# Head outputs and their row sums laid out by transfers, with values interleaved with ones, in a decoder layer with two attentions

## The chip, the cores and the metric

The kernel runs on one core of one Trainium2 chip. The metric is the device time of one execution in microseconds (us). The profile is of one execution of the same program. Its times count from the start of its span. PE is TensorE, DVE is VectorE, ACT is ScalarE, POOL is GpSimd, SP is SyncE (here it only issues transfers).

## What is computed

A pre-norm decoder layer over 32 sequences of 256 tokens with 256 features, in float32:

```python
x = x + self_attention(layernorm(x))     # 16 query heads, 4 key/value heads of 16, rope, causal
x = x + cross_attention(layernorm(x), ctx, mask)   # 16 heads of 16
x = x + ffn(layernorm(x))                # 256 -> 1024 -> 256, relu, rounded to an 8-bit float
```

In both attentions, what concerns us is the end of it:

```python
w = softmax(scores)                              # exp(s - max) / sum
out = einsum('bhqk,bkhd->bqhd', w, v).reshape(b, s, 256)
return out @ Wout + bout
```

## The kernel before

**Tiling.** Two sequences (512 tokens) are one group; 16 groups are worked through by a body with index i, which runs once for the first group, 14 times in a loop, and once for the last, and after it comes an end part for the last cross attention and ffn. One round of the loop is a software pipeline over three groups. On PE its instructions stand in a fixed order, written by hand, and so on every other engine; engines wait for each other only by semaphores. In order of PE a round has these stages, by the names used below:

- E2: the exponentials and the product with the values of the cross attention of group i-1 (`attend(st, 1, i-1, ...)`), 16 score tiles of 128 x 1024
- S1: the first computation of the self attention's scores (12 tiles), from which DVE takes the row maxima, with v2, k2 and out2 in between
- E1: the scores of self attention again, now shifted by the maxima, their exponentials, and the product with the values (`attend(st, 0, i, ...)`), 12 tiles
- M: the middle: ffn tiles, the turned input of group i+1 (xnT1), its latent projection (qa), the projection out1 of self attention, q1, k1, v1, the second norm, and q2
- S2: the first scores of the cross attention (16 tiles), with row maxima on DVE and the ffn between them.

**The end of an attention.** Four units (u = 0 to 3; sequence u // 2, eight heads each) per attention. The product with the values (`times_v`, L1174) is transposed: the values of a head are 16 columns beside 16 columns of ones (V1, V2), so that a unit's result in PSUM (o_ps, 128 partitions x 512) has, for each of four heads, 16 partitions with the output and 16 partitions that all hold the sum. Then:

- `unit_out` (L557): ACT copies o_ps to o_sb (two buffers)
- `unit_turn` (L1178): PE turns o_sb back, four transposes of 128 x 128, into a bank of PSUM (small), tokens on partitions
- `normalise` (L762): DVE takes the reciprocal of the 16 sums of each token, and multiplies 256 outputs of each token by them, into o
- `heads_turned` (L1222): PE turns o again, features on partitions, four transposes for each of two halves (at L997)
- `turns`: ACT copies the two banks to oT (self attention; the memory of q2f) or inT (cross attention)
- `tokens`: PE multiplies by wout or wo2.

`normalise` for units 0 and 1 of the cross attention stands in DVE's order after the masking of tiles 9 and 13 of E2 (`bound`, L776: DVE bounds the exponentials of three tiles in four, L781); units 2 and 3 after the row maxima of tiles 1 and 4 of S1. For self attention, units 0 to 3 stand after the parts of k2 and around the copies of xnT3, the normalised input of group i+1 (xn1), and ahead of the copies of xnT1 into inT, for which the latent projection waits.

**The SP queue.** Keys and queries are split into bfloat16 parts, and SP lays these parts out as stacks with 96 rows (`put_part`, `put_query2`). It issues in a fixed order: in a round x_in, the maxima of cross attention (`put_neg`), the two of self attention, k2 parts 1 to 3 (3, 2 and 1 transfers of 256 KB), `swap_pairs`, the q2 parts, the context, and the parts of q1 and k1 with the other put_neg between. A wait ahead of a transfer holds up all that stand behind it.

Of the kernel before, what the change touches and what calls it, by code (L numbers as in the profile page):

```python
# [23 lines left out]
GB = 2  # L24
# [20 lines left out]
def body_users(prev, nxt):  # L45


    def p(*names):
        return list(names) if prev else []

    def n(*names):
        return list(names) if nxt else []

    return (["k2_0"] + p("m2T_1", "o2t0", "o2t1", "o2t2", "o2t3")
            + ["v2_0", "k2_1"] + p("oT2_0", "oT2_1") + ["m1T_0"] + p("out2_0", "out2_1")
            + ["v2_1", "m1T_1", "o1t0", "o1t1"] + p("xnT3_0", "xnT3_1") + ["o1t2"] + p("h0") + ["o1t3"]
            + n("xnT1_0", "xnT1_1") + ["oT1_0", "oT1_1"] + n("qa") + ["out1_0", "out1_1"]
            + n("q0", "q1") + p("h1") + n("k", "v_0", "v_1") + ["xnT2_0", "xnT2_1"] + p("h2") + ["q2_0", "q2_1"]
            + p("h3", "h4", "h5", "h6", "h7") + ["m2T_0"] + p("ffn0", "ffn1"))


END_USERS = (["m2T_1", "o2t0", "o2t1", "o2t2", "oT2_0", "o2t3", "out2_0", "oT2_1", "out2_1", "xnT3_0", "xnT3_1"]
# [46 lines left out]
def layer(nc, d):  # L109
# [9 lines left out]
    with ExitStack() as stack:  # L119
# [65 lines left out]
        oT = q2f[:, :, :, :].rearrange("p b c q -> p (b c q)").rearrange("p (c t) -> p c t", c=NC)  # L185
# [24 lines left out]
        rsum = sb("rsum", [128, 2, 2, 8])  # L210
        o = sb("o", [128, NBLK, DM])
# [36 lines left out]
        rsum_ready = [sem(f"rsum_ready{n}") for n in range(2)]  # L248
# [47 lines left out]
        def _(sp):  # L296
# [28 lines left out]

            sp.dma_start(x_in[:, :, :], x_v[0]).then_inc(x_loaded, 16)
# [50 lines left out]
            put_neg(END, 1, 1)  # L377
            for r in range(2):
# [7 lines left out]
        def _(pool):  # L386
# [6 lines left out]
            G.memset(V1[:, :, :, HD:32], 1.0).then_inc(made, 1)  # L393
            G.memset(V2[:, :, :, HD:32], 1.0).then_inc(made, 1)
# [124 lines left out]
        def _(act):  # L519
# [33 lines left out]
            def exponentials(st, a, g, with_keys=False):  # L553
# [53 lines left out]
            def values1(st):  # L607
                for r in range(2):
# [4 lines left out]
                    A.activation(V1[:, 2 * r:2 * r + 2, :, 0:HD],  # L613
# [31 lines left out]
            def body(i, prev, nxt):  # L645
# [6 lines left out]
                if prev:  # L652
                    turns(st, "oT2_", inT)
# [4 lines left out]
                turns(st, "oT1_", oT)  # L658
# [34 lines left out]
            for b in range(GB):  # L693
                bk = END.bank(f"oT2_{b}")
                act.wait_ge(small_full[bk], END.this(f"oT2_{b}"))
                bank, free = small[bk], small_free[bk]
                A.activation(inT[:, :, SEQ * b:SEQ * b + SEQ], bank[:, :].rearrange("p (c q) -> p c q", c=NC),
                             ACT.Copy).then_inc(free, 1)
# [7 lines left out]
        def _(dve):  # L706
# [55 lines left out]
            def normalise(st, a, u, g):  # L762

                bk = st.bank(f"o{a + 1}t{u}")
                dve.wait_ge(small_full[bk], st.this(f"o{a + 1}t{u}"))
                bank, free = small[bk], small_free[bk]
                s = bank[:, :].rearrange("p (k h n) -> p k h n", k=2, n=32)
                b, gp = u // 2, u % 2
                V.reciprocal(rsum[:, u % 2, :, :], s[:, :, :, HD]).then_inc(rsum_ready[a], 1)
                dve.wait_ge(rsum_ready[a], UNITS * g + u + 1)  # L770
                out = o[:, 2 * b:2 * b + 2, 128 * gp:128 * gp + 128].rearrange("p k (h n) -> p k h n", n=HD)
                V.tensor_tensor(out, s[:, :, :, 0:HD],
                                rsum[:, u % 2, :, :].unsqueeze(3).broadcast_to([128, 2, 8, HD]),
                                ALU.mult).then_inc(free, 1)
# [65 lines left out]
            def values2(st, r):  # L840
# [3 lines left out]
                for k in range(2):  # L844
                    last = V.tensor_tensor(V2[:, 2 * r + k, :, 0:HD],
# [43 lines left out]
            def cross_bounds(st, g):  # L889
                for t in range(N2):  # L890
                    if bounded(1, t) is not None:
                        bound(g, t)
                    if t in (9, 13):
                        normalise(st, 1, t // 5 - 1, g)

            def body(i, prev, nxt):
# [5 lines left out]
                for t in range(N1):  # L902
                    row_max(0, i, t)
                    if prev and t in (1, 4):
                        normalise(st, 1, 2 if t == 1 else 3, i - 1)
# [24 lines left out]
                normalise(st, 0, 0, i)  # L930
                third("k2", i)
                normalise(st, 0, 1, i)
# [4 lines left out]
                normalise(st, 0, 2, i)  # L937
                normalise(st, 0, 3, i)
# [26 lines left out]
            for u in range(2, UNITS):  # L965
                normalise(END, 1, u, NG - 1)
# [16 lines left out]
        def _(pe):  # L983
# [194 lines left out]
            def unit_turn(st, a, g, u):  # L1178

                bk = st.bank(f"o{a + 1}t{u}")  # L1180
                pe.wait_ge(small_free[bk], st.before(f"o{a + 1}t{u}"))
                bank, filled = small[bk], small_full[bk]
                ob, o_before = o_bank(a, g, u)
                pe.wait_ge(o_free[ob], o_before + 1)
                for k in range(2):
                    for gg in range(2):
                        last = T.transpose(bank[:, 256 * k + 128 * gg:256 * k + 128 * gg + 128],
                                           o_sb[:, u % 2, SEQ * gg + 128 * k:SEQ * gg + 128 * k + 128], ident[:, :])
                last.then_inc(filled, 1)

            def attend(st, a, g, at_end):
# [3 lines left out]
                for t in range(n + LAG):  # L1195
# [22 lines left out]
                    u = (t - LAG - 2) // TPU[a] - 1  # L1218
                    if t == TPU[a] * (u + 1) + LAG + 2 and 0 <= u < UNITS - 1:
                        unit_turn(st, a, g, u)  # L1220

            def heads_turned(st, a):  # L1222
                if st.bank(f"o{a + 1}t3") != st.bank(f"oT{a + 1}_0"):
                    pe.wait_ge(small_free[st.bank(f"o{a + 1}t3")], st.this(f"o{a + 1}t3"))
                for c in range(NC):
                    turned(st, f"oT{a + 1}_{c}", o, c)
# [91 lines left out]
            def body(i, prev, nxt):  # L1318
# [13 lines left out]
                if prev:  # L1332
                    unit_turn(st, 1, i - 1, 3)
# [9 lines left out]
                if prev:  # L1343
                    heads_turned(st, 1)
# [3 lines left out]
                if prev:  # L1348
                    copied(st, "oT2_")
                    tokens(st, "out2", inT, wo2, 0, 0)  # L1350
                self_scores(i, [11])
                if prev:
                    tokens(st, "out2", inT, wo2, 0, 1)
                    tokens(st, "out2", inT, wo2, 1)
# [5 lines left out]
                unit_turn(st, 0, i, 3)  # L1360
# [55 lines left out]
            for b in range(GB):  # L1416
                if b == 1:
                    unit_turn(END, 1, NG - 1, 3)
                    pe.wait_ge(small_free[END.bank("oT2_0")], END.this("oT2_0"))
                    tokens(END, "out2", inT, wo2, 0)  # L1420
                name = f"oT2_{b}"
                for u in range(2 * b, 2 * b + 2):
                    pe.wait_ge(small_free[END.bank(f"o2t{u}")], END.this(f"o2t{u}"))
                bk = END.bank(name)
                pe.wait_ge(small_free[bk], END.before(name))
                bank, filled = small[bk], small_full[bk]
                for c in range(NC):
                    for k in range(2):
                        last = T.transpose(bank[:, SEQ * c + 128 * k:SEQ * c + 128 * k + 128],
                                           o[:, 2 * b + k, 128 * c:128 * c + 128], ident[:, :])  # L1430
                last.then_inc(filled, 1)
            pe.wait_ge(small_free[END.bank("oT2_1")], END.this("oT2_1"))
            tokens(END, "out2", inT, wo2, 1)
# [68 lines left out]
```

## Time and profile before

| | |
|---|---|
| median of 3 runs | 1978.36 us (1977.97 to 1979.83) |
| the profiled execution | 1985.14 us, its span 1983.5 us |
| a round of the loop | 117.47 us (779.60 to 897.07 is the one that is read here) |
| PE busy | 1792.5 us, 90% of the span |
| DVE, ACT, POOL busy | 1391.6, 865.7, 643.4 us |
| mean granted clock of PE | 0.98 |

Busy time of a matmul includes its overlap with the next. A share over the whole span is a mean over stages with different limits, so the stages are read one by one.

### The profile page before, as it was taken

What the parts mean: (1) busy time and instruction counts of PE and PEld (TensorE: products, weight loads), DVE (VectorE), ACT (ScalarE), POOL (GpSimd) and SP (SyncE); (2) the same over time, 40 slices, a digit from 0 to 9 for tenths busy, and PEclk for the clock granted to TensorE, in tenths of its full rate; (3) what the DMA queues carried; (4) which work ended last, traced back from release to release, by engine and by line L of the source; (5) the groups of instructions that cost most, each with busy time, mean ns of one, the idle gap of its engine ahead of it and who ended that gap; (6) DMA issues with size and microseconds to landing.
All of it is one profiled execution on the core that took longest, in us unless ns stands there. A gap on an engine that the chain in (4) does not pass through costs nothing.

```text
span 1983.5 us, 33931 instructions
## 1 busy us (share of the span) xinstructions
PE 1792.5 (90%) x12542; PEld 1036.3 (52%) x12542; DVE 1391.6 (70%) x2192; ACT 865.7 (44%) x1320; POOL 643.4 (32%) x698
## 2 busy tenths in 40 slices
PE   2879999999989999899999989999899999989897
PEld 1545555555545555555555545555555555545554
DVE  4668585785858768585885858768585786858662
ACT  3325344443444335344443544345344543544343
POOL 3241414324151251414324151252415324151300
PEclk9979999999999999999999999999999999999998
DMA  6370543725245270543725245270543725154230
GB/s 166 46 104 12 82 62 46 104 32 78 41 65 85 33 105 20 81 62 46 104 33 81 37 67 82 33 113 14 80 60 46 104 33 84 35 70 70 34 44 11
DMA packets 86606, 124.08 MB, mean 63 GB/s; under 512 B 10481, under 2 KB 53938, under 8 KB 86322
## 3 DMA queue, kind: packets, MB, share of 16 engines
q1 hardware_dynamic: 83650, 115.26, 41.5%
q0 software_dynamic: 2160, 7.87, 1.0%
q10 hardware_dynamic: 768, 0.57, 0.1%
q8 instruction: 19, 0.31, 0.1%
q14 instruction: 9, 0.07, 0.0%
HBM read 21.42 MB, written 8.39 MB: 15 GB/s over the span
## 4 chain that ended last, share of the span: by engine, by line
PE 56%; issue 19%; DVE 12%; POOL 6%; DMA 3%; ACT 2%; SPq 0%; POOLq 0%; ACTq 0%; DVEq 0%
PE small L1013 9%; PE o_ps L1174 7%; PE small L1237 6%; DVE negmax L746 5%; PE score L1139 5%; PE score L1096 5%; PE score L1101 4%; POOL P L469 3%; PE score L1066 3%; PE small L1268 3%; DVE xn L732 2%; DMA Q<-negT 2%; PE small L1284 2%; DVE negparts L757 2%; PE small L997 2%
## 5 line engine op out<-in xcount | busy, mean ns | idle before, releaser
L746 DVE TENSOR_REDUCE negmax<-score 128x4 f32<-128x1024 f32 (+1 forms) x448 | 538.8, 1222 | 124.9 <-PE score L1101 83.2
L570 ACT ACTIVATE P<-score 128x1024 f32<-128x1024 f32 x448 | 447.8, 1025 | 178.7 <-PE score L1116 105.1
L1174 PE MATMUL o_ps<-P,V 128*32 128x256 f32 (+1 forms) x4096 | 283.3, 363 | 25.1 <-POOL P L469 19.8
L781 DVE TENSOR_TENSOR P<-P,cross_bound 128x1024 f32<-128x1024 f32 x192 | 226.5, 1221 | 56.7 <-ACT P L570 50.8
L468 POOL TENSOR_TENSOR carrier<-minus_half 128x1 f32<-128x1 f32 x160 | 56.1, 351 | 644.4 <-ACT P L570 640.2
L1013 PE MATMUL small<-xnT,w 128*128 128x512 f32 x392 | 204.7, 665 | 5.2 <-ACT inT L527 2.7
L1096 PE MATMUL score<-K,Q 96*128 96x256 bf16 x1024 | 155.9, 274 | 56.3 <-issue 32.3
L1174 PEld LDWEIGHTS o_ps<-P,V 128*32 128x32 f32 x4096 | 86.4, 108 | 164.6 <-issue 72.8
L1139 PE MATMUL score<-Q,K 99*128 99x256 bf16 x1024 | 155.8, 275 | 7.5 <-DVE negmax L746 7.4
L408 POOL TENSOR_TENSOR rstd<-vareps,minus_half 128x4 f32<-128x4 f32 x48 | 55.0, 1146 | 307.3 <-DVE vareps L727 307.3
L1101 PE MATMUL score<-cross_q,identb 128*128 128x512 bf16 x512 | 154.2, 382 | 0.0
L1096 PEld LDWEIGHTS score<-K,Q 96*128 96x128 bf16 x1024 | 93.8, 98 | 109.9 <-DVE negmax L746 47.5
L587 ACT ACTIVATE carrier<-minus_half 128x1 f32<-128x1 f32 x128 | 25.7, 201 | 261.6 <-PE small L1268 134.2
L1139 PEld LDWEIGHTS score<-Q,K 99*128 99x128 bf16 x1024 | 84.9, 98 | 94.6 <-issue 61.3
L1013 PEld LDWEIGHTS small<-xnT,w 128*128 128x128 f32 x392 | 74.8, 207 | 100.6 <-issue 62.3
L469 POOL TENSOR_SCALAR_AFFINE_SELECT P<-P 128x512 f32<-128x512 f32 (+1 forms) x160 | 123.5, 772 | 0.0
L832 DVE SCALAR_TENSOR_TENSOR q2f<-small,bq,q2p 128x256 f32<-128x256 f32 x64 | 28.0, 479 | 133.2 <-ACT q2p L597 133.2
L563 ACT ACTIVATE o_sb<-o_ps 128x512 f32<-128x512 f32 x128 | 75.9, 593 | 100.9 <-PE o_ps L1174 100.9
L732 DVE TENSOR_SCALAR xn<-x,moments,rstd 128x256 f32<-128x256 f32 x128 | 78.8, 676 | 36.5 <-POOL rstd L408 36.5
L538 ACT ACTIVATE k2f<-small,bk 128x512 f32<-128x512 f32 x32 | 22.0, 688 | 150.0 <-PE small L1013 150.0
L1116 PE MATMUL score<-Q,K 99*128 99x512 bf16 x256 | 74.3, 382 | 14.0 <-DMA Q<-negT 12.2
L997 PE MATMUL small<-ident,xn 128*128 128x128 f32 x384 | 59.1, 294 | 30.7 <-DVE xn L732 23.2
(141 smaller groups left out, 3034.4 us busy)
## 6 DMA issues: line engine op xcount, KB each, us to landing
Q<-q1p SPq DMA_DIRECT2D x96, 256.0 KB, 7.5
K<-k2p SPq DMA_DIRECT2D x96, 256.0 KB, 8.0
Q<-q2p SPq DMA_DIRECT2D x192, 128.0 KB, 5.0
x_in<-in_x SPq DMA_DIRECT2D x16, 512.0 KB, 7.8
ctxT<-in_ctx SPq DMA_DIRECT2D x16, 512.0 KB, 7.7
k2f<-q1f SPq DMA_DIRECT2D x32, 256.0 KB, 3.5
out_y<-x POOLq DMA_DIRECT2D x15, 512.0 KB, 4.8
K<-k1p SPq DMA_DIRECT2D x96, 64.0 KB, 7.3
```

Of the source, the lines that this page charges most:

```text
L469: G.affine_select(out=p, in_=p, compare_op=ALU.is_ge, fill=0.0, base=0, pattern=[[0, heads], [1, 128]], channel_multiplier=-1).then_inc(pr ...
L570: A.activation(P[:, t % 4, :], score[b][:, :, :], ACT.Exp, scale=SCALE).then_inc(score_free[b], 1)
L732: last = V.tensor_scalar((xn1 if n == 0 else xn)[:, k, :], src[:, k, :], moments[:, k, 0:1], rstd[:, k:k + 1], ALU.subtract, ALU.mult)
L746: V.tensor_reduce(negmax[:, k, h:h + 1024 // w], s.rearrange("p (h w) -> p h w", w=w), AX.X, ALU.max, negate=True).then_inc(score_free[b], 1)
L781: V.tensor_tensor(p, p, cross_bound[:, t % 2, :].unsqueeze(1).broadcast_to([128, 4, SEQ]), ALU.min).then_inc(probs_masked[1], 1)
L997: last = T.transpose(bank[:, 128 * k:128 * k + 128], src[:, k, 128 * c:128 * c + 128], ident[:, :])
L1013: last = T.matmul(bank[0:rows, :], w[:, c, cols], src[:, c, :], start=c == 0, stop=c == NC - 1)
L1096: T.matmul(score[n][:, c, SEQ * j:SEQ * j + SEQ], Q2[0:KROWS, b, h, 128 * (k % 2):128 * (k % 2) + 128], K2[0:KROWS, h, SEQ * b:SEQ * b + S ...
L1101: last = T.matmul(score[n][:, c, :], identb[:, :], again(cross_q[:, k % 2, :], 2), start=False, stop=True, skip_group_check=True)
L1139: last = T.matmul(score[n][:, c, SEQ * j:SEQ * j + SEQ], K2[:, h, SEQ * b + 128 * kb:SEQ * b + 128 * kb + 128], Q2[:, b, h, :], start=j == ...
L1174: last = T.matmul(o_ps[ob][32 * j:32 * j + 32, SEQ * gg + q0:SEQ * gg + SEQ], v, p, start=s == 0, stop=end, tile_position=(0, 32 * j), ski ...
L1237: last = T.matmul(bank[:, DM * k:DM * k + DM], src[:, c, at:at + 128], w[:, c, :], start=c == 0, stop=c == NC - 1)
```

## The change

The 16 values of a head and 16 ones alternate in V1 and V2, so that in o_ps outputs stand on even partitions and sums on odd ones. `unit_turn`, `heads_turned` and the copies of their banks are gone. In their place, for each unit, SP issues four transfers of 64 partitions x 256 elements (64 KB): the even partitions of o_sb to oT (now a buffer of its own) and the odd ones to o_div (the memory of q2f), each for two halves. DVE then takes the reciprocal of o_div (128 x 256 for a unit) and multiplies oT by it in place; both are in SBUF. PE's projections out1 and out2 read oT and wait for o_ready. ACT's `unit_out` waits for the transfers of the unit two before it. The places of `normalise` in DVE's order stay. In SP's order the units of cross attention come after put_neg(1, 1), and those of self attention before and between the parts of k2 and ahead of `swap_pairs`.

```diff
-            + ["v2_1", "m1T_1", "o1t0", "o1t1"] + p("xnT3_0", "xnT3_1") + ["o1t2"] + p("h0") + ["o1t3"]
-            + n("xnT1_0", "xnT1_1") + ["oT1_0", "oT1_1"] + n("qa") + ["out1_0", "out1_1"]
+            + ["v2_1", "m1T_1"] + p("xnT3_0", "xnT3_1") + p("h0")
+            + n("xnT1_0", "xnT1_1") + n("qa") + ["out1_0", "out1_1"]
...
-        oT = q2f[:, :, :, :].rearrange("p b c q -> p (b c q)").rearrange("p (c t) -> p c t", c=NC)
+        o_div = q2f[:, :, :, :].rearrange("p b c q -> p (b c q)").rearrange("p (c t) -> p c t", c=NC)
...
+            def move_heads(a, u, g):
+
+                b, gp = u // 2, u % 2
+                at = slice(SEQ * b, SEQ * b + SEQ)
+                ob, before = o_bank(a, g, u)
+                sp.wait_ge(o_free[ob], before + 1)
+                for gg in range(2):
+                    rows, cols = slice(64 * gg, 64 * gg + 64), slice(SEQ * gg, SEQ * gg + SEQ)
+                    sp.dma_start(oT[rows, gp, at], o_sb[0:128:2, u % 2, cols]).then_inc(o_moved[a][u], 16)
+                    sp.dma_start(o_div[rows, gp, at], o_sb[1:128:2, u % 2, cols]).then_inc(o_moved[a][u], 16)
...
                 if prev:
                     put_neg(st, 1, 1)
+                    for u in range(UNITS):
+                        move_heads(1, u, i - 1)
                 for b in range(GB):
                     put_neg(st, 0, b)
-                for n in range(3):
-                    put_part("k2", n, i)
+                for u in range(UNITS):
+                    move_heads(0, u, i)
+                    if u < 3:
+                        put_part("k2", u, i)
...
-            G.memset(V1[:, :, :, HD:32], 1.0).then_inc(made, 1)
+            G.memset(V1[:, :, :, 1:32:2], 1.0).then_inc(made, 1)
...
                     if u >= 2:
-                        name = f"o{a + 1}t{u - 2}"
-                        act.wait_ge(small_full[st.bank(name)], st.before(name) + 1)
+                        act.wait_ge(o_moved[a][u - 2], 64 * (g + 1))
+                    elif a == 1:
+                        act.wait_ge(o_moved[0][u + 2], 64 * (g + 1))
+                    elif positive(g):
+                        act.wait_ge(o_moved[1][u + 2], 64 * g)
+                        act.wait_ge(small_full[st.bank("out2_1")], st.this("out2_1"))
                     A.activation(o_sb[:, u % 2, :], o_ps[b][:, :], ACT.Copy).then_inc(o_free[b], 1)
...
-                V.reciprocal(rsum[:, u % 2, :, :], s[:, :, :, HD]).then_inc(rsum_ready[a], 1)
...
+                dve.wait_ge(o_moved[a][u], 64 * (g + 1))
+                chain(V.reciprocal(o_div[:, gp, at], o_div[:, gp, at]), inverse_ready[a], UNITS * g + u + 1)
+                V.tensor_tensor(oT[:, gp, at], oT[:, gp, at], o_div[:, gp, at], ALU.mult).then_inc(o_ready[a], 1)
...
-                unit_turn(st, 0, i, 3)
...
-                heads_turned(st, 0)
                 if nxt:
                     latent(st)
-                copied(st, "oT1_")
                 for r in range(2):
+                    pe.wait_ge(o_ready[0], UNITS * i + 2 * r + 2)
                     tokens(st, "out1", oT, wout, r)
```

## Rows read from the trace of the kernel before

**Rows 1.** The page: busy time of each engine.

```profile
PE 1792.5 (90%) x12542; PEld 1036.3 (52%) x12542; DVE 1391.6 (70%) x2192; ACT 865.7 (44%) x1320; POOL 643.4 (32%) x698
```

**Rows 2.** Busy us by engine in stretches: E1 (two), M, S2, E2, S1.

```profile
779.60:787.30 7.70, 6.90 (x56) 3.32 (x54) 5.39 (x18) 5.95 (x7) 4.43 (x10) 1.00 0.01 3
787.30:799.60 12.30, 10.83 (x127) 4.81 (x127) 9.39 (x22) 7.40 (x9) 8.68 (x13) 1.00 0.67 85
799.60:832.40 32.80, 29.29 (x114) 16.82 (x111) 15.28 (x32) 13.13 (x29) 18.27 (x15) 1.00 0.48 68
832.40:855.40 23.00, 21.48 (x144) 14.60 (x145) 20.39 (x20) 5.34 (x10) 6.47 (x4) 1.00 0.86 114
855.40:876.80 21.40, 20.58 (x192) 9.58 (x190) 17.81 (x21) 17.58 (x21) 2.96 (x2) 1.00 0.38 71
876.80:897.07 20.27, 20.05 (x163) 14.54 (x160) 18.60 (x28) 3.82 (x7) 0.00 (x0) 1.00 0.00 1
```

**Rows 3.** Groups of instructions in the same round (780 to 897.5).

```profile
L1187 PE MATMUL small<-ident,o_sb 128*128 128x128 f32 x32 | 5.1, 283 | 0.0
L769 DVE RECIPROCAL rsum<-small 128x16 f32<-128x16 f32 x8 | 2.0, 252 | 3.6 <-PE small L1187 3.6
L772 DVE TENSOR_TENSOR o<-small,rsum 128x256 f32<-128x256 f32 x8 | 3.4, 425 | 0.3
```

**Rows 4.** Timeline of E2 and S1: start, length, instruction, idle before it.

```profile
866.63 0.59 ACT L563 ACTIVATE o_sb<-o_ps 128x512 f32<-128x512 f32 x1
...
870.45 0.25 DVE L769 RECIPROCAL rsum<-small 128x16 f32<-128x16 f32 x1
...
871.08 1.22 DVE L781 TENSOR_TENSOR P<-P,cross_bound 128x1024 f32<-128x1024 f32 x1
...
885.04 0.25 DVE L769 RECIPROCAL rsum<-small 128x16 f32<-128x16 f32 x1
...
873.12 0.64 PE L1174 MATMUL o_ps<-P,V 128*32 128x256 f32 x8
```

**Rows 5.** Issues on SP's queue in the round.

```profile
790.51 4.75 SPq L308 DMA_DIRECT2D K<-k2p  x6
813.79 0.51 SPq L337 DMA_DIRECT2D k2f<-q1f  x1
```

**Rows 6.** The page: transfers, KB each, median us from issue to landing.

```profile
K<-k2p SPq DMA_DIRECT2D x96, 256.0 KB, 8.0
...
K<-k1p SPq DMA_DIRECT2D x96, 64.0 KB, 7.3
k1s<-k1f SPq DMA_DIRECT2D x32, 64.0 KB, 2.0
```

**Rows 7.** Windows while stacks of k2 and the swapped halves are moved.

```profile
795.00:799.00 4.00, 3.17 (x44) 2.10 (x48) 1.59 (x4) 1.06 (x2) 2.26 (x5) 1.00 1.05 118
...
814.90:817.10 2.20, 2.10 (x10) 1.08 (x10) 2.20 (x4) 1.64 (x4) 2.20 (x4) 1.00 0.95 238
```

**Rows 8.** Timeline of E1 and the start of M.

```profile
788.98 0.59 ACT L563 ACTIVATE o_sb<-o_ps 128x512 f32<-128x512 f32 x1
...
799.73 0.60 ACT L563 ACTIVATE o_sb<-o_ps 128x512 f32<-128x512 f32 x1 [2.51 <-PE o_ps L1174]
...
793.47 1.22 DVE L823 TENSOR_TENSOR k2p<-k2f,k2p 128x1024 bf16<-128x1024 f32 x1
...
803.59 1.29 DVE L790 COPY inT<-small 128x512 f32<-128x512 f32 x2 [0.43 <-PE small L997]
...
805.84 1.93 PE L1013 MATMUL small<-inT,wa 128*96 128x512 f32 x4 [0.25 <-ACT q2f L527]
```

**Rows 9.** The end part: PE behind an idle stretch, and two windows after it.

```profile
1954.62 1.97 PE L997 MATMUL small<-ident,xn 128*128 128x128 f32 x8 [4.73 <-DVE xn L732]
...
1957.30:1963.20 5.90, 5.87 (x7) 2.52 (x8) 0.00 (x0) 0.78 (x2) 0.00 (x0) 0.50 0.00 0
1963.20:1974.20 11.00, 11.00 (x26) 4.56 (x24) 0.00 (x0) 4.68 (x12) 0.00 (x0) 1.00 0.00 1
```

More of the change, by code:

```diff
@@ L209, in layer @@
         o_sb = sb("o_sb", [128, 2, 512])
-        rsum = sb("rsum", [128, 2, 2, 8])
-        o = sb("o", [128, NBLK, DM])
+        oT = sb("oT", [128, NC, TOK])
         inT = sb("inT", [128, NC, TOK])
@@ L247, in layer @@
         neg_stacked = [[sem(f"neg_stacked{n}_{b}") for b in range(GB)] for n in range(2)]
-        rsum_ready = [sem(f"rsum_ready{n}") for n in range(2)]
+        o_moved = [[sem(f"o_moved{a}_{u}") for u in range(2 * GB)] for a in range(2)]
+        inverse_ready = [sem(f"inverse_ready{n}") for n in range(2)]
+        o_ready = [sem(f"o_ready{n}") for n in range(2)]
         full = {"q1": q1f, "k1": k1f, "q2": q2f, "k2": k2f}
@@ L377, in _ @@
             put_neg(END, 1, 1)
+            for u in range(UNITS):
+                move_heads(1, u, NG - 1)
             for r in range(2):
@@ L392, in _ @@
             G.memset(minus_half[:, :], -0.5).then_inc(made, 1)
-            G.memset(V1[:, :, :, HD:32], 1.0).then_inc(made, 1)
-            G.memset(V2[:, :, :, HD:32], 1.0).then_inc(made, 1)
+            G.memset(V1[:, :, :, 1:32:2], 1.0).then_inc(made, 1)
+            G.memset(V2[:, :, :, 1:32:2], 1.0).then_inc(made, 1)
             for a in range(2):
@@ L651, in body @@
                 keys(st, 1)
-                if prev:
-                    turns(st, "oT2_", inT)
                 maxima(st, 0, 0)
@@ L657, in body @@
                     hidden(st, [0])
-                turns(st, "oT1_", oT)
                 if nxt:
@@ L692, in _ @@
             exponentials(END, 1, NG - 1)
[L693 to L698, printed above, removed]
             turns(END, "xnT3_", xnT3)
@@ L760, in cut_max, with normalise @@
                 V.tensor_tensor(p[2], r, p[1], ALU.subtract).then_inc(neg_step[a], 1)
[L762 to L767, printed above, removed]
-                b, gp = u // 2, u % 2
-                V.reciprocal(rsum[:, u % 2, :, :], s[:, :, :, HD]).then_inc(rsum_ready[a], 1)
[L770 to L774, printed above, removed]
+            def normalise(a, u, g):
+                b, gp = u // 2, u % 2
+                at = slice(SEQ * b, SEQ * b + SEQ)
+                dve.wait_ge(o_moved[a][u], 64 * (g + 1))
+                chain(V.reciprocal(o_div[:, gp, at], o_div[:, gp, at]), inverse_ready[a], UNITS * g + u + 1)
+                V.tensor_tensor(oT[:, gp, at], oT[:, gp, at], o_div[:, gp, at], ALU.mult).then_inc(o_ready[a], 1)
             def bound(g, t):
@@ L844, in values2 @@
                 for k in range(2):
-                    last = V.tensor_tensor(V2[:, 2 * r + k, :, 0:HD],
+                    last = V.tensor_tensor(V2[:, 2 * r + k, :, 0:32:2],
                                            bank[:, 256 * k:256 * k + 256].rearrange("p (h n) -> p h n", n=HD),
@@ L893, in cross_bounds @@
                     if t in (9, 13):
-                        normalise(st, 1, t // 5 - 1, g)
+                        normalise(1, t // 5 - 1, g)
             def body(i, prev, nxt):
@@ L904, in body @@
                     if prev and t in (1, 4):
-                        normalise(st, 1, 2 if t == 1 else 3, i - 1)
+                        normalise(1, 2 if t == 1 else 3, i - 1)
                     if t == 5:
@@ L928, in body @@
                 second("k2", i)
-                normalise(st, 0, 0, i)
+                normalise(0, 0, i)
                 third("k2", i)
-                normalise(st, 0, 1, i)
+                normalise(0, 1, i)
                 if prev:
@@ L936, in body @@
                     norm_apply(0, x_in, i + 1)
-                normalise(st, 0, 2, i)
-                normalise(st, 0, 3, i)
+                normalise(0, 2, i)
+                normalise(0, 3, i)
                 if nxt:
@@ L965, in _ @@
             for u in range(2, UNITS):
-                normalise(END, 1, u, NG - 1)
+                normalise(1, u, NG - 1)
             dve.wait_ge(y_stored, 16 * (NG - 1))
@@ L1176, in times_v @@
                 last.then_inc(pv_done, 1)
[L1178 to L1189, printed above, removed]
             def attend(st, a, g, at_end):
@@ L1217, in attend @@
                         times_v(a, g, t - LAG)
[L1218 to L1226, printed above, removed]
             def tokens(st, name, src, w, r, only=None):
@@ L1348, in body @@
                 if prev:
-                    copied(st, "oT2_")
-                    tokens(st, "out2", inT, wo2, 0, 0)
+                    pe.wait_ge(o_ready[1], UNITS * (i - 1) + 2)
+                    tokens(st, "out2", oT, wo2, 0, 0)
                 self_scores(i, [11])
                 if prev:
-                    tokens(st, "out2", inT, wo2, 0, 1)
-                    tokens(st, "out2", inT, wo2, 1)
+                    tokens(st, "out2", oT, wo2, 0, 1)
+                    pe.wait_ge(o_ready[1], UNITS * i)
+                    tokens(st, "out2", oT, wo2, 1)
                 attend(st, 0, i, "norm3" if prev else None)
@@ L1415, in _ @@
             attend(END, 1, NG - 1, None)
[L1416 to L1433, printed above, removed]
+            for r in range(2):
+                pe.wait_ge(o_ready[1], UNITS * (NG - 1) + 2 * r + 2)
+                tokens(END, "out2", oT, wo2, r)
             pe.wait_ge(xn_ready[2], NG)
```

11 lines of the change are left out of this document (3 added, 8 removed).

## The prediction, made before the result was known

> **What bounds the kernel now.** I read the page first: PE is busy for 1792.5 of 1983.5 us [rows 1]. That makes an argument for taking work from PE, but a mean over stages can't settle it, so I cut one round of 117.47 us into its stages [rows 2]. The reader should see three kinds. In E2 and S1 PE is busy for 20.58 of 21.40 and 20.05 of 20.27 us, but DVE is close behind with 17.81 and 18.60. In S2 DVE has 20.39 of 23.00. In the middle M PE has 29.29 of 32.80 us while DVE, ACT and POOL are half idle, but there PE stands in a chain: the latent projection waits for the copies of the turned input, which stand behind the four normalise steps on DVE. Last, the transfers: they are idle in the first part of E1 and in S1, and saturated when stacks are laid out (share 0.67 over the second part of E1, 0.86 in S2).
>
> **What is removed.** PE loses 32 transposes of o_sb, busy for 5.1 us in the round [rows 3], and 16 of o, at the same price another 2.5: 7.6 us at most a round, 0.6 for each group of four. ACT loses four copies a round, in places where it waits for PE. DVE loses the reciprocal of 128 x 16 and the product from PSUM, 252 + 425 = 0.68 us a unit [rows 3].
>
> **What is added on DVE.** A reciprocal of 128 x 256 in place of 128 x 16. The product of 256 elements from PSUM takes 425 ns, and another operation on 1024 elements takes 1220 [rows 3, 4]; the line through both has 1.04 ns an element and a start of 158 ns. An ordinary operation on 16 elements would then take 175 ns; this one took 252. Either the 77 ns are a fixed delay: then 256 elements cost 0.158 + 0.266 + 0.077 = 0.50 us. Or everything beyond the start grows with the elements: (252 - 158) / 16 = 5.9 ns each, so 0.158 + 256 x 5.9 ns = 1.67 us. I take 1.67, since a reciprocal that costs more than its share on 16 elements looks like several steps per element, and keep 0.50 as the other bound. With a product of 0.42 a unit costs 2.1 us on DVE in place of 0.68: +1.42, or +0.24 by the low bound.
>
> The Trainium skill, "VectorE: DVE Perf Modes" (Walkthrough: the 8-slice pipeline in each mode), says that the reciprocal runs as an iterated divide with a repeat count of 8. Taken as eight cycles an element at the 0.96 GHz of its overview page, that would be an estimate of 2.1 us for 256 elements; the sum below would be about 35 us higher. The trace has only the 16-element form, which fits either.
>
> **What is added on SP and the transfers.** Four issues for each unit, 32 a round. An issue of 64 partitions takes 0.51 us, and six issues of 128 partitions took 4.75 with their waits [rows 5]; I take 0.57. The nearest transfer in size is k1s, 64 KB, which landed 2.0 us after its issue on an idle queue [rows 6]. So a unit is in place 3 x 0.57 + 2.0 = 3.7 us after ACT has copied it, if nothing is ahead of it. If something is, the rows show what happens: K<-k1p has the same 64 KB, but goes out behind 256 KB transfers, and took 7.3 us [rows 6]. The stacks move slowly: 118 GB/s at a full share, while the swapped halves reach 238 [rows 7]. A move reads and writes 64 partitions like the swap, so I take 238 GB/s, 1.1 us for a unit's 262 kB; 2.2 us by the slow row is the other bound.
>
> **E1 and M.** In the round, unit 0 is copied by 789.57 (788.98 + 0.59) [rows 8]. SP issues its moves to 791.9 and they land at 793.3. Next on SP are three transfers of k2's first part, ready at 790.5 [rows 5]; they are queued from 791.9 and move 786 kB at 118 GB/s, 6.7 us, from 792.9 to 799.6. Unit 1 is queued behind them: 800.7. Second part of k2, 524 kB: 805.1. Unit 2: 806.2. Third part: 808.4. Unit 3 (copied at about 801, since ACT waits for unit 1's move): 809.5. ACT's wait costs nothing further. DVE normalises unit 0 at 793.3 to 795.4, does the third part of k2 (1.2 us [rows 8]), waits for unit 1 and is done at 802.8, copies xnT3 and makes xn1, units 2 and 3, done at 811.6; then the copies of xnT1 (1.3 us), so that the latent projection starts at 813.1. Before, the copies started at 803.59 and the projection at 805.84 [rows 8]: 7.3 us later, although two turns are gone. Everything behind it (out1, residual, norm, q2, S2) is chained to it by PE's order. 16 rounds x 7.3 = 117 us. k2's stacks land late too, but cross scores need them only in S2, over 20 us later. With the other bounds: reciprocal 0.50 gives 6.1; slow moves give 10.6.
>
> **E2.** Unit 0 is copied by 867.22, its moves land at 870.9. DVE is there at 870.45 [rows 4] and waits 0.5; behind it on DVE stands the masking of tile 10, now 871.08 to 872.30. It ends at 870.9 + 2.1 + 1.2 = 874.2. PE multiplied that tile at 873.12 and could now at 872.5: PE stalls 1.7. The second unit adds 1.42 on DVE, of which the 1.2 us that DVE idles there (for ACT) take most. DVE enters S1 2.2 us late.
>
> **S1.** Two more units, 2 x 1.42, and DVE has 1.67 us of idle time [rows 2] to take them: 2.2 + 2.8 - 1.6 = 3.4 to 3.5. The second of these units stands at 885.04 [rows 4]; its moves have landed by then. PE, with its turns gone, can't use it, for it waits for score banks that DVE's maxima free. So E2 and S1 are 3.5 us longer, not shorter by the 3.6 us of their six groups of transposes: 15 x 3.5 = 52 us. With the short reciprocal this is about 0.
>
> **The clock.** PE will idle for some 5 us ahead of ffn tile 0 (it needs xnT3's copies, behind unit 1), and again ahead of the latent projection. The end part shows what follows: idle for 4.73 us, then a granted clock of 0.50 (1.2 GHz) for 5.90 us, in which PE did 7 matmuls; at 1.00 it did 26 in 11.00 [rows 9]. At half the clock for 5.9 us about 3 us are lost. 16 x 3 = 48 us; bounds 0 and 5 a round.
>
> **End part.** Its last unit goes through moves and a longer normalise in place of two turns: +3 us.
>
> **Sum.** 117 + 52 + 48 + 3 = 220 us on a profiled execution of 1985.14 (span 1983.5), whose median is 6.8 us lower: 1978.4 + 220 = 2199 us. For ACT's V1 and DVE's V2 with a stride of two elements (0.28 and 0.42 us now) I add nothing: ACT and DVE idle there, and doubling the DVE ones would cost at most 0.8 us a round.
>
> **Rivals.**
> - The moves don't wait for k2's stacks (queue order matters less than I read). Unit 3 copied at 799.7 lands at 803.4, normalised 805.5, projection at 807.0, so +1.2 a round, no long idle and no clock: 19 + 52 + 3, 2053 us. Against it speaks 7.3 against 2.0 us for the same 64 KB.
> - Short reciprocal, clock kept: 16 x 6.1 + 3, about 2080 us. For it speaks that no row has the long form.
> - Slow moves and a long fall of the clock: 16 x (10.6 + 5) + 52 + 3, about 2280 us.
> - Faster: moves land within 1 us, not behind k2, and the reciprocal is short. Unit 0 in E2 is then there at 869.9, before DVE, and the turns' time is gained: 1.0 in E2, 1.0 in S1, 0.9 in M; 2.9 x 16 = 46, so 1932 us. The point that decides is the landing: unit 3 of E1 has to be in place by about 802.4. If the whole 7.6 us a round came off, it would be 1857. Against it: no SBUF transfer of the trace lands in under 2.0 us.
> - No difference: gains and losses would have to cancel.
>
> **Chances.** The forecast, 2120 to 2240 by itself: 0.45. Moves not queued: 0.15. Short reciprocal with the clock kept: 0.20. Worse: 0.12. Faster: 0.06. Same: 0.02. A change of 0.2% is about what a measurement of this kernel can tell from none. Slower takes 0.92. The range leaves out the faster case and the tail of the worst: 2045 to 2265.
>
> **What the profile after would show.** The reciprocal's row at 128 x 256 near 1.67 us. Moves of units 1 to 3 of self attention landing 5 us or more after issue, but those of cross attention in about 2. PE idle ahead of the projection on xnT1's copies, with DVE before that waiting for a transfer, and windows of clock 0.5 in M. In S1, score matmuls waiting for DVE's maxima. M is where most of the time is; S2 is unchanged. I am wrong if unit 3's moves land by 804, if the reciprocal is about 0.5 us, or if the clock stays at 1.00.

## The result, and the profile after

The changed kernel takes 2268.1 us in the median (2267.2 to 2269.9), 14.6% more than before (ratio 1.1462, 95% interval 1.1442 to 1.1482). That is 289 us where 220 were forecast, and 3 us over the upper end of the range.

The page of the changed kernel: busy time, and the groups that answer to [rows 1] and [rows 3]. Each group is line, engine, operation, count | busy, mean ns | idle just before it and what ended it.

```profile
PE 1816.6 (80%) x11774; PEld 1000.4 (44%) x11774; DVE 1589.9 (70%) x2192; ACT 829.5 (37%) x1256; POOL 646.3 (29%) x698
...
L779 DVE RECIPROCAL q2f<-q2f 128x256 f32<-128x256 f32 x128 | 224.1, 1751 | 169.9 <-DMA q2f<-o_sb 169.8
...
L584 ACT ACTIVATE o_sb<-o_ps 128x512 f32<-128x512 f32 x128 | 76.0, 594 | 146.2 <-DMA q2f<-o_sb 102.1
...
K<-k2p SPq DMA_DIRECT2D x96, 256.0 KB, 7.6
...
oT<-o_sb SPq DMA_DIRECT2D x256, 64.0 KB, 2.0
q2f<-o_sb SPq DMA_DIRECT2D x256, 64.0 KB, 2.0
```

PE has 768 matmuls less and is busy for 24 us more. A slower clock explains that: its mean granted clock fell from 0.98 to 0.91. The reciprocal costs 1751 ns (1.67 us forecast). Ahead of the reciprocals DVE waits for 170 us in all, nearly all of it for the moves.

One round, cut as in [rows 2]; the columns are the stretch, its length, busy time of PE, PE's weight loads, DVE, ACT, POOL, the granted clock, the DMA share and GB/s. The stretches are E1 to the end of its scores, the wait behind it up to the latent projection, the rest of M, S2, E2, S1.

```profile
885.86:904.50 18.64, 16.40 (x159) 6.88 (x161) 14.73 (x34) 13.32 (x16) 13.37 (x22) 1.00 0.31 51
904.50:921.13 16.63, 5.25 (x37) 2.60 (x29) 10.22 (x14) 1.38 (x3) 0.00 (x0) 0.73 0.81 102
921.13:951.26 30.13, 28.10 (x82) 15.08 (x83) 11.47 (x22) 10.74 (x24) 18.12 (x15) 0.87 0.36 56
951.26:974.28 23.02, 21.51 (x145) 14.60 (x145) 20.41 (x20) 5.34 (x10) 6.47 (x4) 1.00 0.86 114
974.28:998.19 23.91, 21.22 (x184) 9.02 (x182) 20.93 (x21) 17.59 (x21) 2.97 (x2) 0.93 0.41 85
998.19:1022.11 23.92, 19.78 (x146) 13.85 (x143) 21.30 (x28) 2.71 (x5) 0.00 (x0) 0.93 0.07 23
```

S2 takes 23.02 us, as before (23.00). In the second stretch PE is busy for 5 of 16.6 us while the DMA share is 0.81. In S1 DVE is busy for 21.30 us, more than the whole stage took before (20.27).

The end of E1 and the start of M, in the timeline of the same round, to be held against [rows 8]:

```profile
898.82 0.59 ACT L584 ACTIVATE o_sb<-o_ps 128x512 f32<-128x512 f32 x1
...
909.09 0.60 ACT L584 ACTIVATE o_sb<-o_ps 128x512 f32<-128x512 f32 x1 [6.13 <-DMA q2f<-o_sb]
...
909.03 1.75 DVE L779 RECIPROCAL q2f<-q2f 128x256 f32<-128x256 f32 x1 [5.36 <-DMA q2f<-o_sb]
...
917.66 1.75 DVE L779 RECIPROCAL q2f<-q2f 128x256 f32<-128x256 f32 x1 [0.93 <-DMA q2f<-o_sb]
...
912.54 3.37 PE L1019 MATMUL small<-xnT,w 128*128 128x512 f32 x4 [7.25 <-DVE xnT L796]
...
921.13 3.73 PE L1019 MATMUL small<-inT,wa 128*96 128x512 f32 x4 [3.69 <-DVE inT L796]
```

Unit 1 is copied by 899.41 and its moves are there at 909.0. DVE waits 5.36 us for them with the copies of xnT3 queued behind, and PE idles 7.25 us for those copies. ACT can't copy unit 3 before, since it shares o_sb's buffer with unit 1. The projection starts 35.27 us after E1's start; before it was 26.24. It then takes 3.73 us in place of 1.93: the clock has fallen.

The table below has mean times over the last 13 rounds of the loop, worked out in all traces from the starts of PE's instructions. "E1 + wait" reaches from E1's first scores to the latent projection, "rest of M" from there to S2. In the last column stands the median of the runs. Every kernel here is told in the next section.

```
                     E1+wait  rest of M    S2     E2     S1   round   median us
before                 26.40    27.96    23.01  21.39  20.07  118.83   1979
after                  35.19    30.44    23.01  23.96  23.96  136.56   2268
layout                 26.40    27.83    23.01  21.39  20.06  118.70   1980
long_recip             29.63    27.61    23.01  22.23  23.76  126.24   2109
k2_last                27.79    30.56    23.01  24.06  24.04  129.46   2151
no_recip               33.38    30.47    23.01  20.60  20.57  128.05   2139
k2_last_no_recip       26.74    30.17    23.01  20.61  20.81  121.34   2025
warm                   35.21    28.53    23.02  24.12  24.12  134.99   2242
k2_last_warm           27.73    27.78    23.02  24.05  24.22  126.80   2115
k2_on_act              37.27    28.41    23.01  23.90  24.03  136.62   2271
later                  35.18    29.98    23.02  24.27  24.94  137.39   2281
k2_last_later          27.78    30.33    23.01  20.43  26.10  127.66   2124
k2_last_later_warm     27.83    27.85    23.01  20.43  26.18  125.30   2092
```

A round lost 17.7 us: 8.8 up to the projection, 2.5 in the rest of M, 6.5 in E2 and S1.

The round of [rows 2] is not a typical one. It is one of two, of the 14 in the loop, in which the kernel before has a granted clock of 1.00 in all of M; the rest of M then takes 26.6 us. In the other 12 the mean granted clock there is 0.94, and it takes 27.8 to 28.4 us. The stretch in which it falls in another round, as a window of the kernel before:

```profile
341.80:345.30 3.50, 3.50 (x9) 1.58 (x8) 0.00 (x0) 1.20 (x2) 3.50 (x5) 0.51 0.08 20
```

So the kernel before already pays for the clock in M, in most rounds.

### The profile page after: what moved, and what is told of

Same layout as the page of the kernel before. It is cut to its first block, busy times and chain, and to the rows that moved or that the text cites. A ratio compares the mean times of both kernels' runs of the same rounds, so it can differ in the third digit from the quotient of the medians.

```text
span 2266.9 us, 32761 instructions
## 1 busy us (share of the span) xinstructions
PE 1816.6 (80%) x11774; PEld 1000.4 (44%) x11774; DVE 1589.9 (70%) x2192; ACT 829.5 (37%) x1256; POOL 646.3 (29%) x698
## 4 chain that ended last, share of the span: by engine, by line
PE 36%; issue 28%; DVE 19%; DMA 6%; POOL 5%; SPq 3%; ACT 3%; ACTq 0%; DVEq 0%; POOLq 0%
DVE negmax L758 8%; PE small L1019 7%; PE score L1102 4%; PE score L1107 4%; PE small L1221 4%; DVE q2f L779 3%; DMA q2f<-o_sb 3%; POOL P L486 3%; PE score L1145 3%; PE o_ps L1180 3%; PE small L1252 2%; DVE xn L744 2%; DMA Q<-negT 2%; PE small L1268 2%; DVE negparts L769 2%
## 5 line engine op out<-in xcount | busy, mean ns | idle before, releaser
L779 DVE RECIPROCAL q2f<-q2f 128x256 f32<-128x256 f32 x128 | 224.1, 1751 | 169.9 <-DMA q2f<-o_sb 169.8
L1180 PE MATMUL o_ps<-P,V 128*32 128x256 f32 (+1 forms) x4096 | 288.1, 371 | 54.3 <-DVE P L787 36.0
L1019 PE MATMUL small<-xnT,w 128*128 128x512 f32 x392 | 232.7, 742 | 117.4 <-DVE xnT L796 112.4
L485 POOL TENSOR_TENSOR carrier<-minus_half 128x1 f32<-128x1 f32 x160 | 45.7, 285 | 740.3 <-ACT P L591 734.8
L1019 PEld LDWEIGHTS small<-xnT,w 128*128 128x128 f32 x392 | 84.3, 233 | 227.1 <-DVE xnT L796 115.9
L1145 PE MATMUL score<-Q,K 99*128 99x256 bf16 x1024 | 168.4, 291 | 7.5 <-DVE negmax L758 7.4
L486 POOL TENSOR_SCALAR_AFFINE_SELECT P<-P 128x512 f32<-128x512 f32 (+1 forms) x160 | 137.5, 860 | 0.0
L1019 PE MATMUL small<-inT,wa 128*96 128x512 f32 x64 | 58.6, 1070 | 56.3 <-DVE inT L796 55.4
```

The costliest lines, as they stand in the source:

```text
L486: G.affine_select(out=p, in_=p, compare_op=ALU.is_ge, fill=0.0, base=0, pattern=[[0, heads], [1, 128]], channel_multiplier=-1).then_inc(pr ...
L779: chain(V.reciprocal(o_div[:, gp, at], o_div[:, gp, at]), inverse_ready[a], UNITS * g + u + 1)
L1019: last = T.matmul(bank[0:rows, :], w[:, c, cols], src[:, c, :], start=c == 0, stop=c == NC - 1)
L1145: last = T.matmul(score[n][:, c, SEQ * j:SEQ * j + SEQ], K2[:, h, SEQ * b + 128 * kb:SEQ * b + 128 * kb + 128], Q2[:, b, h, :], start=j == ...
L1180: last = T.matmul(o_ps[ob][32 * j:32 * j + 32, SEQ * gg + q0:SEQ * gg + SEQ], v, p, start=s == 0, stop=end, tile_position=(0, 32 * j), ski ...
```

## The experiments

The theory was the prediction's: three terms that add up, the moves behind k2's stacks, the long reciprocal on DVE, and the clock. The main rivals were that the transfers as such, their issue and their landing, are the cost; and that the stride or the clock alone is.

### The layout alone

```diff
 # the kernel before, with
-            G.memset(V1[:, :, :, HD:32], 1.0).then_inc(made, 1)
+            G.memset(V1[:, :, :, 1:32:2], 1.0).then_inc(made, 1)
...
-                V.tensor_tensor(out, s[:, :, :, 0:HD],
+                V.tensor_tensor(out, s[:, :, :, 0:32:2],
...
```

> The kernel before, with only the values and the ones interleaved; the transposes there and back stay. My theory: the stride of two costs ACT and DVE nothing that PE waits for, so within 0.2% of before (1979 us). Rival: strided writes of V and strided reads in normalise cost something, up to 8 x 0.3 us a round, +1% at most.

Measured: 1979.5 us, ratio 0.9995 (0.9986 to 1.0005). Interleaving costs nothing; all of the loss is in the way back.

### The long reciprocal alone, in the kernel before

```diff
+                V.reciprocal(spare[:, :], minus_half_row[:, :])
                 V.reciprocal(rsum[:, u % 2, :, :], s[:, :, :, HD]).then_inc(rsum_ready[a], 1)
```

Both new buffers are 128 x 256 in SBUF.

> The kernel before, with a reciprocal of 128 x 256 in SBUF (its result is not used) ahead of each of the eight short ones. My theory: some 1.75 us each on DVE; in E2 and S1 DVE becomes the limit, +4 us together, and in E1 and M the copies ahead of the latent projection come some 4 us later; about +8 us a round, 2100 us (2070 to 2130). Rival (only the transfers cost): under +1%.

Measured: 2108.5 us, ratio 1.0647 (1.0630 to 1.0665). E2 and S1 lost 0.8 and 3.7 us, E1 with its wait 3.2. So this one instruction, with no transfer near it and all transposes in place, makes the kernel 6.5% slower.

### k2's parts behind the moves

```diff
                 for u in range(UNITS):
                     move_heads(0, u, i)
-                    if u < 3:
-                        put_part("k2", u, i)
+                for n in range(3):
+                    put_part("k2", n, i)
```

> The changed kernel, with all of k2's parts issued after the four units' moves of self attention. My theory: the moves no longer stand behind 1.5 MB at 119 GB/s; they land 2.0 us after issue, the latent projection starts 6 to 7 us earlier and the clock loses less; 16 x 7 = 110 us, so about 2155 us (2120 to 2180). Rival (issue and landing of the moves themselves cost, or the transfers share one limit whatever their order): over 2240 us.

Measured: 2150.6 us, ratio to before 1.0847 (1.0827 to 1.0867), 118 us less than the changed kernel. E1 with its wait fell from 35.19 to 27.79 us, and no other stage moved by more than 0.12. The moves of self attention now land 1.9 to 2.1 us after their issue (mean of 13 rounds for each). The timeline of DVE in that kernel:

```profile
991.34 1.74 DVE L779 RECIPROCAL q2f<-q2f 128x256 f32<-128x256 f32 x1
993.11 0.42 DVE L780 TENSOR_TENSOR oT<-oT,q2f 128x256 f32<-128x256 f32 x1
993.45 1.28 DVE L796 COPY xnT<-small 128x512 f32<-128x512 f32 x2
994.65 1.37 DVE L744 TENSOR_SCALAR xn<-x_in,moments,rstd 128x256 f32<-128x256 f32 x4
995.94 1.74 DVE L779 RECIPROCAL q2f<-q2f 128x256 f32<-128x256 f32 x1
```

No wait stands ahead of units 1 and 2 any more. DVE now runs without a break up to the copies of xnT1, and is itself what the projection waits for. The 16 moves of self attention are not the trouble; what they compete with is.

### No reciprocal

```diff
-                chain(V.reciprocal(o_div[:, gp, at], o_div[:, gp, at]), inverse_ready[a], UNITS * g + u + 1)
```

> The changed kernel without the reciprocal: oT is multiplied by the sums, so the output is another one. My theory: E2 and S1 get back 5 of the 6.35 us that they lost (two waits for transfers stay), and E1 with M about 2; 7 us a round, about 2160 us (2130 to 2190). Rival (transfers and clock are nearly all of it): over 2220 us.

Measured: 2138.6 us, ratio to before 1.0795 (1.0777 to 1.0813), 129 us less than the changed kernel. E2 and S1 took 41.17 us together, 6.75 less, where 5 were expected. Before the change they took 41.46: without any division at all, the moves and the loss of six groups of transposes shorten these stages by 0.3 us.

### Both together

> k2's parts last and no reciprocal (the output is another one). My theory, if the terms add up: E2 and S1 as without the reciprocal (41.2 us together, 41.5 before), and the projection starts no later than before, since the last unit's moves land at once and DVE is free: 26 us or less from E1's start. What is left is the clock, if PE idles at all: 1965 to 2000 us. Rival (issue and landing latency of 32 transfers a round cost by themselves): over 2030 us.

The two diffs above in one kernel. Measured: 2024.9 us, ratio 1.0227 (1.0210 to 1.0245), outside what was expected, on the slow side. The terms do add up (118 + 129 = 247, and 243 us came off). What I had left out is that the clock falls nonetheless: PE's longest wait, ahead of the projection, is 2.65 to 2.79 us in the rounds of the loop, and the rest of M takes 30.17 us, 2.2 more than before, which is 35 of the 47 us that are left.

### The clock

```diff
+            def keep_busy(g, n):
+
+                bank, before = tile("E1", g, N1 - 1)
+                pe.wait_ge(score_free[bank], before + 1)
+                for _ in range(n):
+                    T.matmul(score[bank][:, 0, :], identb[:, :], again(causal_k, 4), start=True, stop=True,
+                             skip_group_check=True)
...
+                    keep_busy(i, 30)
                     copied(st, "xnT3_")
                     hidden(st, [0])
...
+                if prev:
+                    keep_busy(i, 14)
                 if nxt:
                     latent(st)
```

In `k2_last_warm` the numbers of matmuls are 7 and 13.

> The changed kernel with 30 matmuls of 128x512 (bf16, into a score bank that is free) in PE's gap ahead of ffn tile 0 and 14 ahead of the latent projection. The two gaps last 7.25 and 3.7 us, the fillers 6.5 and 3.0, so they delay nothing by themselves. My theory: the clock stays at 1.00 in M, the stretch from the projection to S2 falls from 30.4 to 26.6 or 28 us and E1 with its wait doesn't change: -2.5 to -3.8 a round, 2210 to 2230 us. Rival (the clock costs nothing there, the chain through DVE and POOL sets the end): over 2255 us.

> The same fillers (7 and 13, for gaps of 1.80 and 3.21 us) in the kernel with k2's parts last. My theory: from 2150 to 2090 to 2115 us. Rival: over 2140 us.

Measured: 2242.3 us (ratio to before 1.1325, 1.1305 to 1.1344), 26 less than the changed kernel, where 38 to 58 were expected: the rest of M came down to 28.5 us, short of the 26.6 to 28. The granted clock there is then 0.94 in most rounds, which is that of the kernel before, and not 1.00. `k2_last_warm`: 2115.3 us (1.0690, 1.0672 to 1.0708), 35 less than k2_last, at the edge of the range. In both, E1 with its wait didn't change: the fillers only sit in gaps. Windows in the changed kernel itself, at the waits of M, of E2 and of S1, show what they fill:

```profile
905.00:908.50 3.50, 0.29 (x12) 0.02 (x3) 0.00 (x0) 0.00 (x0) 0.00 (x0) 1.00 1.10 151
908.50:912.50 4.00, 0.00 (x0) 0.00 (x0) 3.44 (x5) 0.60 (x1) 0.00 (x0) 0.51 1.08 116
...
921.00:925.00 4.00, 3.87 (x5) 1.63 (x6) 0.07 (x1) 0.11 (x1) 0.00 (x0) 0.50 0.00 0
...
993.00:997.00 4.00, 3.56 (x25) 1.51 (x26) 4.00 (x4) 1.02 (x1) 0.00 (x0) 0.61 0.10 34
...
1006.50:1011.00 4.50, 4.48 (x25) 3.41 (x26) 4.45 (x5) 0.00 (x0) 0.00 (x0) 0.62 0.00 0
```

The first two are PE's gap, the third is the projection at a granted clock of 0.50. The last two stand behind the waits of E2 (1.87 us) and S1 (3.74 us): there, too, the clock falls just when PE could catch up.

### The division on POOL

```diff
+                G.tensor_tensor(o_div[:, gp, at], o_div[:, gp, at], minus_one[:, 0:1].broadcast_to([128, SEQ]),
+                                ALU.pow).then_inc(inverse_ready[a], 1)
```

The product goes to POOL as well, and k2's parts stand last.

> k2's parts last, and POOL in place of DVE takes the inverse (a power of -1, 128 x 256) and the product. It shows what the power costs on POOL, of which the trace of before has only 128 x 4 (1.15 us). If it costs under 2 us for 256, E2 and S1 fall below 41 us together and the whole to under 2050 us; if it grows with the elements at the 4-element price less its start, anything up to 20 us each, and the whole above 3000 us.

Measured once: 6887 us. The group of the power:

```profile
L498 POOL TENSOR_TENSOR q2f<-q2f,minus_one 128x256 f32<-128x256 f32 x128 | 5267.8, 41154 | 189.3 <-DMA q2f<-o_sb 189.3
```

41 us for each unit, twice what I had as the worst. A power on POOL can't relieve DVE.

### Queue order or shared engines

```diff
+                    if a == 0 and t == 9:
+                        put_k2(0, g)
+                    if a == 0 and t == 11:
+                        put_k2(1, g)
...
                 unit_out(UNITS - 1)
+                if a == 0:
+                    put_k2(2, g)
```

`put_k2` issues the same transfers from ACT; SP issues the moves alone.

> The changed kernel with k2's six transfers issued by ACT, at the times at which they became ready, so that they run in another queue but still at the same time as the moves. It tells whether the moves wait because of the order of their queue, or because the transfer engines are shared. My theory (queue order): moves of units 1 to 3 land some 3 us after issue, the projection starts 5 us or more earlier than in the changed kernel, under 2200 us; ACT's issues cost part of it. Rival (the engines are busy with stacks, whichever queue holds them): landing stays at 6 to 9 us, over 2240 us.

Measured: 2271.2 us, ratio to before 1.1466 (1.1447 to 1.1485), which is the changed kernel's. My theory fell and the rival held. The page shows that k2 did run in a queue of its own (packets, MB, share of the 16 engines):

```profile
q1 hardware_dynamic: 110786, 123.67, 34.7%
q10 hardware_dynamic: 14592, 25.75, 8.0%
```

The moves to oT in M and E1 of one round land no earlier than before (the changed kernel has 2.0/6.8/8.7):

```profile
DMA to landing us min/median/max: 2.0/5.6/11.0
```

And the window in which they wait:

```profile
901.50:916.00 14.50, 5.52 (x70) 2.49 (x69) 4.37 (x4) 3.57 (x5) 4.61 (x8) 0.85 1.04 133
```

The DMA share is 1.04 while they wait, at 133 GB/s, where k2's stacks alone reach 117 at a full share (a window of `k2_last`, in which they come after the moves):

```profile
871.00:879.00 8.00, 7.02 (x16) 4.26 (x17) 1.54 (x3) 0.59 (x1) 0.00 (x0) 0.60 1.06 117
```

So it is not the order of one queue that delays the moves: the 16 transfer engines are taken by the stacks. In this round a move issued by SP 0.6 us after one of ACT's stacks also landed 0.3 us after it, 11.0 us after its own issue, though only moves stood in SP's queue. What helps is to start the stacks when nothing urgent is under way.

That the whole time is the same is in part chance. ACT's issues put off the copy of unit 1 by 1.2 us and its moves land 4 us later than in the changed kernel, so E1 with its wait takes 2.1 us more; the rest of M takes 2.0 us less, at a granted clock of 0.94 in most rounds and not 0.87.

### Other places for DVE's steps

```diff
-                    if prev and t in (1, 4):
-                        normalise(1, 2 if t == 1 else 3, i - 1)
+                    if prev and t in (3, 6):
+                        normalise(1, 2 if t == 3 else 3, i - 1)
```

> The changed kernel with DVE's normalise of units 2 and 3 of cross attention after the row maxima of tiles 3 and 6 of S1, in place of 1 and 4. My theory: in S1, beyond the time of the reciprocals, DVE waited 1.5 us for unit 2's moves, with the maxima that PE needs queued behind; two maxima first cover that wait, S1 falls from 23.96 to 22.5, the whole by 15 x 1.5 = 22 us to 2245. Rival (S1 is set by DVE's busy time alone, a wait early in it is made good later): within 5 us of 2268.

Measured: 2281.2 us, ratio to before 1.1513 (1.1489 to 1.1536), 13 us more than the changed kernel. The theory fell: the wait for unit 2's moves went (1.49 us), S1 still grew by 1.0. In the timeline new waits stand later in the stage, of PE for DVE and then of DVE for PE:

```profile
1023.16 1.04 PE L1072 MATMUL score<-K,Q 96*128 96x256 bf16 x4 [2.42 <-DVE negmax L758]
...
1029.60 1.22 DVE L758 TENSOR_REDUCE negmax<-score 128x8 f32<-128x1024 f32 x1 [1.80 <-PE score L1087]
```

The window of these last microseconds:

```profile
1025.00:1030.00 5.00, 5.00 (x26) 3.88 (x24) 2.50 (x3) 0.25 (x1) 0.00 (x0) 0.60 0.02 5
```

PE idles 2.42 us behind the second reciprocal, and at a granted clock of 0.60 it then has out2 to do between the scores, while DVE waits for it. E2, which this edit doesn't touch, is 0.3 us longer too.

```diff
 # with k2_last and the change above
-                    if t in (9, 13):
-                        normalise(1, t // 5 - 1, g)
+                    if t in (10, 14):
+                        normalise(1, 0 if t == 10 else 1, g)
```

> k2's parts last, the later places in S1, and in E2 units 0 and 1 after the masking of tiles 10 and 14 in place of 9 and 13. My theory: in E2 the masking of tile 10 no longer stands behind a wait and a reciprocal, so PE's stall of 1.9 us goes, but the next maskings come later; E2 falls by 1 to 1.5 us, S1 by 1.5; 2150 less 40, 2105 to 2120 us. Rival: only S1 gains, 2130 us.

> The kernel of k2_last_later with the fillers of k2_last_warm. If the terms add up, 35 us below k2_last_later, 2070 to 2085 us, the best form of the change that I know, and still over the kernel before, as the reciprocals stay. Rival (with the later places PE is the limit and the fillers cost): no gain.

Measured: 2123.9 us (ratio to before 1.0720, 1.0698 to 1.0742) and, with the fillers, 2091.7 us (1.0561, 1.0543 to 1.0578): 27 less than k2_last and another 32 less. Both are above the ranges that were expected (2105 to 2120 and 2070 to 2085). E2 fell by 3.6 us to 20.43, below the kernel before, and has a granted clock of 1.00 again; I put that down to tile 10's masking, which no longer stands behind a reciprocal. S1 gave 2.1 of it back. The best form of the change is still 5.6% slower than the kernel before it. Not tested are a third buffer for o_sb, so that ACT need not wait for unit 1's moves, and a reciprocal of the 16 sums before they are laid out as 256 elements.

## Why the prediction was wrong

The direction and the three mechanisms were right; the total was 69 us short, and it fell out of the range by 3. By the prediction's steps:

- **Layout: right.** Nothing, by `layout`.
- **Reciprocal on DVE: right.** 1.75 us against 1.67, which is 6.2 ns for each element beyond 16. That 1.67 was taken and not 0.50 was a judgement; [rows 3] allowed both. The prediction's estimate of 2.1 us, worked out from the repeat count in the Trainium skill, "VectorE: DVE Perf Modes" (Walkthrough: the 8-slice pipeline in each mode), is above the measurement, which decides. With the prediction's start of 158 ns, the same estimate makes 0.29 us of 16 elements, where the row had 0.25, so the row fitted it less well than the prediction says.
- **Issue and landing: right.** The moves of cross attention land in 2.0 us; an issue takes 0.60 us in the median (0.57 taken).
- **E1 and M: right in its place, near in its size, wrong in its cause.** 8.8 us a round for 7.3. Taking k2's stacks out of the way gave back 7.4. I called it queue order; `k2_on_act` shows that another queue changes nothing. The arithmetic (bytes ahead, by their rate) held since it is the same for both. It was short because unit 1's moves landed 2.0 us later after E1's start than the sum has it: k2's first part was there 1.5 us later than forecast, and the four moves behind it took 1.6 us and not 1.1. The first round lost 14.6 us and not 10.3.
- **The clock: right in M that it falls, partly by luck in its size.** 2.5 us a round for 3; the fillers give 1.9 to 2.8 of it back. But the 3 us were meant from a clock of 1.00, as in [rows 2]. From the 26.6 us that the rest of M takes at 1.00, 3.8 us are lost, and the kernel before lost 1.4 of these on the mean already. And I priced it in M alone. It falls behind the new waits in E2 and S1 as well, to 0.93 on the mean of each.
- **E2 and S1: the step that failed, in S1.** 6.4 us a round for 3.5, 95 us for 52. E2 grew by 2.6 us, near the 2.2 by which DVE was to enter S1 late. S1 grew by 3.9 us, for 1.2. The failed sentence is that DVE "has 1.67 us of idle time [rows 2] to take them". The added work was sized right: DVE is busy in S1 for 21.30 us and was for 18.60, 2.7 more for 2.8. But the idle time was not used up; it is 23.92 - 21.30 = 2.62 us. A wait for unit 2's moves was added (1.49 us), which I had not looked for, having placed unit 3's landing but not unit 2's. And idle time that stands where PE is late can't take a reciprocal from elsewhere: `long_recip`, with no moves, has 3.9 us more of DVE's work in S1 (mean of 13 rounds), still 1.46 us of idle time, and S1 is 3.7 us longer. Over both stages DVE's added work is 6.0 us in both kernels; `long_recip` lost 4.5, the changed kernel 6.5. The other 2 us are the waits for the moves and what follows them.
- **End part:** from the start of the last E2 to the end, 6.8 us for 3. PE idles 5.83 us for the last unit ahead of out2.

How much of the 6.5 us is the clock, no run measured by itself; none put fillers into PE's gaps of 1.87 us (E2) and 3.74 us (S1). Rounds of one kernel that differ in the granted clock give an estimate. S1 of `long_recip` in two rounds:

```profile
1053.72:1076.97 23.25, 20.42 (x163) 14.35 (x160) 22.31 (x33) 3.79 (x7) 0.00 (x0) 1.00 0.00 1
1179.66:1203.46 23.80, 21.65 (x163) 15.53 (x160) 22.30 (x33) 3.79 (x7) 0.00 (x0) 0.93 0.00 1
```

That is 0.6 us for a fall to 0.93. In `no_recip`, S1 takes 20.6 us at 1.00 and 22.1 to 22.3 at 0.92, some 1.6 more. The changed kernel has 0.93 in E2 and in S1, so by this estimate 1 to 3 of the 6.5 us are the clock.

By the traces of the two profiled executions the loss is 14.6 us in the first group from E1 to S2, 157.5 in the 14 rounds of the loop (8.8 + 2.4 each), 9.4 in the last group, 95.4 in E2 and S1, 6.8 behind, and less 0.3 in the rest: 283.4 us, the difference of the spans (2266.9 - 1983.5). The medians lie 289 us apart, since the profiled execution before was 6 us above its median. With the prediction's terms, E1, M and the clock were 182 us for 165, and E2, S1 and the end part 102 for 55.

Where the 7.6 us of PE work went: E2 and S1 were limited by DVE as soon as PE got faster, and gained 0.3 us with no division at all; in M the transposes were off the path as soon as PE waited for transfers.

## What to carry to other kernels

Price an operation at the shape that the change gives it: the sums were 16 elements a partition with tokens on partitions, and 256 with features on partitions, and that alone was nearly half of the loss (129 of 289 us came off without it). Before a transfer takes the place of work on a busy engine, look at the DMA share in that very stretch: where it is near 1.0, its landing time is that of the bytes ahead, whichever queue issues it, and moving the bulk transfers was worth 118 us here. Of two nearly balanced engines, idle time of the second is no reserve: ask who ends it. A stall of PE can be paid a second time by the clock. And read several rounds before taking one as typical: the one read here was among two in 14 that ran M at full clock.

## What the runs showed of the hardware that was not expected

- A power on POOL costs 41.2 us for 128 x 256 and 1.14 for 128 x 4 in the norms of the same kernel; from both, an estimate of 0.16 us for each element of a partition.
- Short gaps of PE go with a fall of its clock. With a longest wait of 2.65 to 2.79 us ahead of M (`k2_last_no_recip`) the rest of M took 2.2 us more. In the kernel before, PE has no gap over 1.5 us between E1's start and the fall, and still M has 0.94 in 12 of 14 rounds.
- Two hardware queues gave the moves no share of their own: in one round they landed after up to 11.0 us with k2 in another queue, and after up to 8.7 with k2 in the same.
